# Input products of a four-layer graph network made four pairs of row blocks ahead of their use, with 14 more rows of partial sums in the first stage

**Trace summary.** How to read it: one execution, slowest core, us unless ns; L and a number is a source line. 1 busy time by engine, 2 the same in 40 slices (tenths; PEclk the granted TensorE clock), 3 DMA queues, 4 the chain that set the end, 5 groups by cost and what they waited for, 6 DMA issues and landing times.

```text
span 937.1 us, 11794 instructions
## 1 busy us (share of the span) xinstructions
PE 909.9 (97%) x4614; PEld 454.0 (48%) x4614; DVE 518.9 (55%) x1102; ACT 327.3 (35%) x455; POOL 145.7 (16%) x179
## 2 busy tenths in 40 slices
PE   4899999999999999999999999999999999999997
PEld 2455455445444454545545454554545444554544
DVE  4555444447898966675846346373655652333416
ACT  5777777743553222131312225142333410010101
POOL 2112222133223001020111021222110100000000
PEclk9999999999999999999999999999999999999999
DMA  9999999977775765634452376566565298666431
GB/s 369 388 376 378 380 376 379 389 248 278 288 254 200 299 225 218 252 123 170 154 223 95 128 276 221 180 227 203 181 223 158 58 319 318 181 214 190 161 109 45
DMA packets 83366, 221.48 MB, mean 236 GB/s; under 512 B 21360, under 2 KB 60784, under 8 KB 62832
## 3 DMA queue, kind: packets, MB, share of 16 engines
q1 hardware_dynamic: 73616, 183.52, 55.5%
q0 software_dynamic: 5888, 33.56, 9.3%
q10 hardware_dynamic: 3808, 3.67, 1.2%
HBM read 159.91 MB, written 56.62 MB: 231 GB/s over the span
## 4 chain that ended last, share of the span: by engine, by line
PE 70%; DMA 14%; DVE 7%; ACT 5%; issue 2%; POOL 1%; ACTq 0%; SPq 0%; DVEq 0%
PE bank L890 58%; DMA arena<-in_adj 13%; PE bank L840 7%; PE bank L718 4%; ACT field L954 3%; DMA field<-s_slabs 1%; DVE stats L1125 1%; DVE arena L1308 1%; ACT arena L1004 1%; DVE field L1358 1%; DVE arena L1379 1%; DVE field L1362 1%; DVE arena L1324 1%; POOL root L633 0%; ACT field L1019 0%
## 5 line engine op out<-in xcount | busy, mean ns | idle before, releaser
L890 PE MATMUL bank<-field 128*128 128x512 fp8e4 x2688 | 585.0, 379 | 2.1 <-DMA field<-s_slabs 1.0
L890 PEld LDWEIGHTS bank<-field 128*128 128x128 f16 x2688 | 262.5, 98 | 315.4 <-DMA field<-s_slabs 1.5
L718 PE MATMUL bank<-field 128*128 128x512 fp8e4 x1024 | 231.4, 384 | 1.1 <-DVE field L1172 1.1
L718 PEld LDWEIGHTS bank<-field 128*128 128x128 f16 x1024 | 101.0, 99 | 117.0 <-issue 5.0
L954 ACT ACTIVATE field<-arena,tiny 128x2048 fp8e4<-128x2048 f32 x64 | 128.1, 2001 | 50.8 <-DMA arena<-in_adj 50.7
L1411 DVE TENSOR_TENSOR arena<-bank,arena 128x512 f32<-128x512 f32 x48 | 32.9, 690 | 155.3 <-PE bank L890 108.5
L1058 ACT ACTIVATE arena<-arena,pooled_unit 128x512 f16<-128x512 f32 x47 | 32.6, 718 | 172.0 <-DVE arena L1411 107.8
L1050 ACT COPY arena<-bank 128x512 f32<-128x512 f32 x36 | 20.4, 582 | 186.8 <-PE bank L890 186.8
L1416 DVE SCALAR_TENSOR_TENSOR arena<-arena,pooled_unit 128x512 f16<-128x512 f32 x47 | 34.3, 751 | 65.6 <-ACT arena L1058 65.6
L1004 ACT ACTIVATE arena<-arena,ln_bias,ln_scale 128x256 f32<-128x256 f32 x88 | 45.6, 589 | 69.1 <-DVE ln_bias L1336 69.1
L840 PE MATMUL bank<-slots,arena 128*128 128x256 f16 x576 | 67.0, 273 | 0.7 <-DVE arena L1526 0.7
(11 more groups left out here) (112 smaller groups left out, 553.2 us busy)
## 6 DMA issues: line engine op xcount, KB each, us to landing
arena<-in_adj SPq DMA_DIRECT2D x64, 1024.0 KB, 6.9
field<-s_slabs SPq DMA_DIRECT2D x60, 1024.0 KB, 5.6
s_slabs<-field POOLq DMA_DIRECT2D x24, 1024.0 KB, 4.4
arena<-x_between_layers SPq DMA_DIRECT2D x24, 512.0 KB, 5.2
x_between_layers<-arena SPq DMA_DIRECT2D x22, 512.0 KB, 3.3
s_slabs<-field SPq DMA_DIRECT2D x4, 1024.0 KB, 5.0
raw_blocks<-field SPq DMA_DIRECT2D x4, 1024.0 KB, 9.4
field<-raw_blocks SPq DMA_DIRECT2D x4, 1024.0 KB, 6.5
```

What stands on the lines that cost most here:

```text
L718: done = nc.tensor.matmul(bank_[:, :], g[:, j, s, c * P:(c + 1) * P], columns(ch, j), start=(first and s == 0), stop=(last and s == 1))
L890: done = nc.tensor.matmul(bank[BANK_OF[k]][:, :], t_at(layer, b)[:, T_PLACE[k], q, h, :], rhs[:, CHUNKS[layer - 1][b] * CT + q, :], start= ...
```

**Timings so far.**

| what | value |
|---|---|
| median of 3 runs | 940.26 us (936.63 to 941.43) |
| the profiled execution | 939.1 us, span 937.1 us |
| PE busy | 909.9 us, 97% |
| DVE busy | 518.9 us, 55% |
| ACT busy | 327.3 us, 35% |
| POOL busy | 145.7 us, 16% |
| DMA moved | 221.48 MB, 236 GB/s on average |

**Computes.**

```python
def _layernorm(x, axis=-1, eps=1e-05):
    m = jnp.mean(x, axis=axis, keepdims=True)
    v = jnp.var(x, axis=axis, keepdims=True)
    return (x - m) / jnp.sqrt(v + eps)

def L0(x, adj, weightr, weightd, bias):
    A = adj + eye(4096)
    dinv = rsqrt(A.sum(axis=1))
    A = A * dinv[:, None] * dinv[None, :]
    h = concatenate([x[:2048] @ weightr, x[2048:] @ weightd])
    return leaky_relu(A @ h + bias, 0.01)
def L1(x, adj, W, b):      # a_norm from the plain row sums
    return (a_norm @ x) @ W.T + b
def L2(x, adj, W, b):      # adj + eye, column sums
    return tanh((A @ x) @ W.T + b)
def L3(x, adj, deg, W, b):
    return relu(((adj + eye) / deg @ x + x) @ W + b)

deg = maximum((adj != 0).sum(-1), 1.0)
for L in (L0, L1, L2, L3):     # x is 4096x256, adj 4096x4096 of zeros and ones, symmetric, ones on its diagonal
    x = x + L(maximum(_layernorm(x), 0.0), adj, ...)
```

**Change tried.** Pairs 0 to 4 go through transposes and input product before row block 2 is streamed, and from there the product of pair i + 4 is made behind row block 2i. Each product is copied from its bank into the g of the next pair, as f32 (`park_y0`), and g is made from there. The first two pairs of x and the input weights are loaded ahead of the adjacency matrix. The last 8 row blocks allow 8 steps of partial sums instead of 6, and four units of partial sums reach rows 20 and 22 instead of 18. The first row of slabs in layer 3 has its second slab load ahead of the store of x. The diff, cut:

```diff
+LEAD = 4
...
 UNITS = PARKED + ((7, 0, 2, 12), (7, 1, 4, 14), (6, 1, 4, 16), (6, 0, 6, 18), (5, 1, 6, 18), (5, 0, 6, 18),
-                  (4, 1, 6, 18), (4, 0, 6, 18), (3, 0, 0, 18), (3, 1, 0, 18))
+                  (4, 1, 6, 20), (4, 0, 6, 22), (3, 0, 0, 22), (3, 1, 0, 22))
...
-        while len(steps) < BURST and u < len(UNITS) and at < min(UNITS[u][3], there):
+        while len(steps) < (BURST if j < T - 2 * LEAD else BURST + 2) and u < len(UNITS) and at < min(UNITS[u][3], there):
...
-        x_pairs = slots[:, 1:3]
         park_y0 = slots[:, 0].rearrange("p a c -> p (a c)")
         w_in = slots[:, 3:5].rearrange("p w k n -> p (w k n)").bitcast(F16) \
             .rearrange("p (w s k n) -> p w s k n", w=2, s=2, k=KT)
-        hT = slots[:, 5].rearrange("p a c -> p (a c)").bitcast(F16) \
-            .rearrange("p (s k b n) -> p s k b n", s=2, k=KT, b=2)
+        def hT_of(i):
+
+            first = part(6 * CW, KT * C) if i == 1 else slots[:, 5].rearrange("p a c -> p (a c)")
+            return first.bitcast(F16).rearrange("p (s k b n) -> p s k b n", s=2, k=KT, b=2)
+
+        def x_pair(i):
+            return slots[:, 0 if i == 2 else 1 + i % 2]
+
+        def y0_parked_at(i):
+
+            return g[:, 2 * i + 2:2 * i + 4].rearrange("p j h c -> p (j h c)").bitcast(F32)
...
-            sp.dma_start(x_pairs[:, 0], x_in_pairs[0]).then_inc(x_pair_in[0], 16)
+            for i in range(2):
+                sp.dma_start(x_pair(i), x_in_pairs[i]).then_inc(x_pair_in[i], 16)
+            for i, w in enumerate((wr, wd)):
+                sp.dma_start(w_in_raw[:, i], w.rearrange("(k p) n -> p k n", p=P)).then_inc(w_in_loaded, 16)
             for k in range(2 * T):
                 if k >= STAGES:
                     sp.wait_ge(a8_made, k + 1 - STAGES)
                 sp.dma_start(stage[:, k % STAGES, :],
                              adj[(k // 2) * P:(k // 2 + 1) * P, (k % 2) * (N // 2):(k % 2 + 1) * (N // 2)]) \
                     .then_inc(stage_in[k % STAGES], 16)
-                if k == 0:
-                    for i, w in enumerate((wr, wd)):
-                        sp.dma_start(w_in_raw[:, i], w.rearrange("(k p) n -> p k n", p=P)).then_inc(w_in_loaded, 16)
-                if k == 2:
-                    sp.dma_start(x_pairs[:, 1], x_in_pairs[1]).then_inc(x_pair_in[1], 16)
+                if k == 1:
+                    sp.dma_start(x_pair(2), x_in_pairs[2]).then_inc(x_pair_in[2], 16)
+                if k in (2, 4):
+                    sp.wait_ge(hT_copied, 2)
+                    i = 3 if k == 2 else 4
+                    sp.dma_start(x_pair(i), x_in_pairs[i]).then_inc(x_pair_in[i % 2], 16)
...
                         load_diag_part(0)
+                    if layer == 3 and i == 0:
+                        more(1)
...
-            rsqrt_var(0)
+            pool.wait_ge(power_made, 1)
+            for i in range(3):
+                rsqrt_var(i)
+            pool.wait_ge(ident2_made, 1)
             for j in range(T):
-                if j > 0 and j % 2 == 0 and j // 2 + 1 < T // 2:
-                    rsqrt_var(j // 2 + 1)
+                if j > 2 and j % 2 == 0 and j // 2 + LEAD < T // 2:
+                    rsqrt_var(j // 2 + LEAD)
+                if j == 0:
+                    rsqrt_deg(0)
                 pool.wait_ge(a8_made, 2 * j + 2)
                 q = j % CT
                 at = a8[:, j % H // CT, j // H, j, q * P:(q + 1) * P]
                 pool.tensor_tensor(at, at, ident2[:, :], ALU.subtract, saturate=False).then_inc(diag_added, 1)
-                if j < 2 or j % 2:
+                if j % 2:
                     rsqrt_deg(j)
-                if j == 0:
-                    rsqrt_var(1)
+                if j in (0, 1, 3):
+                    rsqrt_var(3 + (j + 1) // 2)
...
                 pe.wait_ge(h_made, i + 1)
+                if i > 1:
+                    pe.wait_ge(y0_parked, 1 if i == 2 else i)
                 for k in range(KT):
                     for b in range(2):
-                        last = nc.tensor.transpose(input_bank[:, (k * 2 + b) * P:(k * 2 + b + 1) * P],
-                                                   x_pairs[:, i % 2, b, k * P:(k + 1) * P], ident[:, :])
+                        last = nc.tensor.transpose(bank_in(i)[:, (k * 2 + b) * P:(k * 2 + b + 1) * P],
+                                                   x_pair(i)[:, b, k * P:(k + 1) * P], ident[:, :])
...
             transpose_h(0)
+            transpose_h(1)
...
-            pe.wait_ge(w_in_made, 1)
             input_product(0)
-            for i in range(T // 2):
-                if i > 0:
-                    pe.wait_ge(g0_made, weighed(2 * i + 1))
-                    if i + 1 < T // 2:
-                        transpose_h(i + 1)
+            input_product(1)
+            pe.wait_ge(g0_made, weighed(0))
+            stream(0)
+            transpose_h(2)
+            input_product(2)
+            pe.wait_ge(g0_made, weighed(1))
+            stream(1)
+            transpose_h(3)
+            partial_burst(1, bursts[1])
+            input_product(3)
+            transpose_h(4)
+            input_product(4)
+            for i in range(1, T // 2):
+                pe.wait_ge(g0_made, weighed(2 * i + 1))
+                if 1 < i < T // 2 - LEAD:
+                    transpose_h(i + LEAD)
                 for b in range(2):
                     j = 2 * i + b
                     if j == T - 1:
                         break
-                    if i == 0:
-                        pe.wait_ge(g0_made, weighed(j))
-                        if b == 1:
-                            transpose_h(1)
                     stream(j)
+                    if j == 2:
+                        transpose_h(1 + LEAD)
                     if j == T - 2:
                         stream(T - 1)
                         pe.wait_ge(maxes_part_made, 2)
                         nc.tensor.transpose(input_bank[0:4, 0:P], maxes_part[:, :], ident[:, :]).then_inc(maxes_turned, 1)
                     partial_burst(j, bursts[j])
-                    if b == (i == 0) and i + 1 < T // 2:
-                        input_product(i + 1)
+                    if b == 0 and i + LEAD < T // 2:
+                        input_product(i + LEAD)
...
-                    if (c, j) in ((0, 22), (1, 26)):
+                    if (c, j) in ((0, 26), (1, 30)):
...
                 act.wait_ge(hT_done, i + 1)
-                if i > 0:
+                if i > 1:
                     act.wait_ge(y0_done, i)
-                nc.scalar.activation(hT[:, 0].rearrange("p k b n -> p (k b n)"), input_bank[:, :], ACT.Relu) \
+                nc.scalar.activation(hT_of(i)[:, 0].rearrange("p k b n -> p (k b n)"), bank_in(i)[:, :], ACT.Relu) \
                     .then_inc(hT_copied, 1)
-                if i + 2 < T // 2:
-                    act.dma_start(x_pairs[:, i % 2], x_in_pairs[i + 2]).then_inc(x_pair_in[i % 2], 16)
+                if 2 < i < T // 2 - 2:
+                    act.dma_start(x_pair(i + 2), x_in_pairs[i + 2]).then_inc(x_pair_in[i % 2], 16)

             act.wait_ge(tiny_made, 1)
+            act.wait_ge(ident_made, 1)
+            nc.scalar.activation(ident2[:, :], ident[:, :], ACT.Identity, bias=tiny[:, 0:1], scale=2.0, saturate=False) \
+                .then_inc(ident2_made, 1)
+            for i in range(2):
+                copy_hT(i)
             for j in range(T):
                 if j == T - CT:
                     act.wait_ge(partial_copied, last_parked + 1)
                 convert(j, 0)
                 convert(j, 1)
-                if j % 2 == 0:
-                    copy_hT(j // 2)
+                if 1 <= j <= 3:
+                    copy_hT(j + 1)
+                elif j % 2 == 0 and 1 + LEAD <= j // 2 + LEAD - 1 < T // 2:
+                    copy_hT(j // 2 + LEAD - 1)
...
+            def park_y0(i):
+
+                dve.wait_ge(y0_done, i + 1)
+                V.tensor_copy(y0_parked_at(i), bank_in(i)[:, :]).then_inc(y0_parked, 1)
...
+                if i < T // 2 - 1:
+                    dve.wait_ge(y0_parked, i + 1)
+                    y0 = y0_parked_at(i)
+                else:
+                    dve.wait_ge(y0_done, i + 1)
+                    y0 = input_bank
                 pair = g[:, 2 * i:2 * i + 2]
...
+            make_w_in(0)
+            lower_pair(1)
+            make_w_in(1)
+            var_pair(2)
+            weigh_degrees(0, 1)
+            park_y0(0)
+            weigh(0, 1)
+            scale_pair(2)
+            park_y0(1)
+            var_pair(3)
+            scale_pair(3)
+            lower_pair(2)
+            weigh_degrees(1, 1)
+            weigh(1, 1)
+            park_y0(2)
+            var_pair(4)
+            scale_pair(4)
+            lower_pair(3)
+            park_y0(3)
+            weigh_degrees(3, 2)
+            lower_pair(4)
+            weigh(3, 2)
+            park_y0(4)
+            var_pair(5)
+            scale_pair(5)
+            for i in range(1, T // 2):
```

(67 more changed lines are left out.)

30 lines of the change are left out of this document (19 added, 11 removed).

**After the run.** The kernel now needs 1.3% more time.

The changed kernel takes 952.19 us (949.91 to 954.84), the kernel before, run beside it, 938.96 us (936.63 to 941.43): a ratio of 1.0128, interval [1.0094, 1.0162]. The forecast was 937.8 us, with a range that ended at 941.5 us. The profiled executions are 939.1 us (span 937.1) and 949.9 us (span 947.9), so the traces explain 10.8 us, of the 13.2 us between the medians.

A forecast was written before the change was run, and what follows sets the result against it. The prediction took the DMA to bound the matrix stream, VectorE the turn from layer 0 to 1, then TensorE. Some 1.5 us from chunk 3 and up to 1.0 us from the slab: 940.3 - 2.5 = 937.8 us, range 932.5 to 941.5.

The forecast's parts named there:

- The DMA paces the stream, so the head start can't shorten it: Adjacency matrix stream: a head start of 4 to 5 us can't shorten a stage the DMA paces with the same bytes.
- the strongest way to the other side: Stream: copies into g and a megabyte of x and weights ahead delay g and stream end by 3 us, giving 943 us.
- its second half, the copies into g: Within the slower case: copies of 16 products into g cost VectorE some 11 us more.
- Three pairs of transposes and products fill TensorE's wait of 4.11 us at 32 us: Early stream: three pairs of transposes and products, about 2 us a pair, fill TensorE's 4.11 us wait.
- The 14 more rows ride in place of the last pairs' products: Late stream: 28 matmuls, 6.1 us, replace the last four pairs' products and transposes; last burst ends within 1 us of before.
- Fewer matmuls for chunk 3 bring VectorE 1.5 us: Behind the stream: 16 matmuls fewer before chunk 3, 3.5 us; VectorE had waited only 1.48 us, so some 1.5 us gained.
- The early slab saves up to 1.0 us: Layer 3: the slab it waited for, now loaded earlier, brings up to 1.0 us.

**Why the prediction was wrong.**

**The main cause.** The change delays the stream of the matrix at its start, puts more work between the end of the stream and the first transposes back, and holds a store in layer 3. In the traces of before and after the three are of about one size, 3.6, 3.5 and 3.7 us of the 10.8 us between the spans, with 0.1 us at the turn to layer 1 (rounded). In the medians, which are 13.2 us apart, the late stream is the largest: with the other two undone 6.6 us stay. About half of this was shown alone: in the kernel before, with nothing changed but that the second pair of x and both input weights (0.75 MB) are loaded ahead of the first half row block of the matrix, the time rose from 939.96 to 943.41 us (ratio 1.0043, interval [1.0024, 1.0061]); the conversions started 3.2 us late at the first and, in the trace of an execution 3.1 us above the median, 7.0 us late at the last.

**"The DMA paces the stream, so the head start can't shorten it": right, and read only to one side.** The DMA did stay the pace, 0.99 busy from 45 to 180 us before and after. A stage that the DMA paces can't be shortened by TensorE, but all that keeps the DMA from its work lengthens it. The forecast took equal bytes for an equal end. In fact the order of the first bytes decides when ScalarE frees the first of the three stage buffers (first conversion at 10.78 instead of 7.81 us, and at 6.5 us in two variants that load the matrix ahead of the weights) and so when the fourth half row block can be loaded; the seventh conversion came 5.1 us late, and the last 5.0 us. The step had been named as the strongest way to the other side, as a delay of the stream by 3 us, and was given too small a chance: 0.07 for slower by over 0.5%. Whether its second half, the copies into g, costs anything is not shown. The 15 copies took VectorE 10.3 us. In the changed kernel the distance is 5.1 us at the seventh conversion and 5.0 us at the last, but in three kernels with the same first loads and copies it grew from 5.0 to 5.4 us at the seventh to 6.6, 8.0 and 9.2 us at the last; in the kernel with the early loads and no copies it grew from 6.1 to 7.0 us, with 9.7 us in between.

**"Three pairs of transposes and products fill TensorE's wait of 4.11 us at 32 us": the wait went, others came.** From 23.0 to 51.7 us TensorE stood idle for 4.6 us before and for 6.9 us after, now in pieces of at most 1.6 us, nearly all for VectorE's transposed pairs, products and g. Up to 51.7 us it was busy for 33.6 us, before for 34.0: it had gained nothing. At the end of the stream TensorE waited 1.19 us for the last pair's g, and its stream of row block 30 began 3.6 us late. In a variant of the changed kernel with the matrix loaded first, in which SyncE's waits for transposed pairs made the last conversion 11.7 us late, the span grew by 11.7 us as well.

The Trainium skill, "DMA: Bandwidth & Descriptors", in the section on the anatomy of one DMA, says that "DMA engines do not wait on semaphores" and that any such wait is made by the issuing sequencer before it dispatches. The traces agree: in that variant a load of x that waited for a transposed pair on SyncE let the matrix loads behind it wait until 37.03 us, with the DMA engines 0.48 busy from 32 to 40 us, and in the changed kernel a slab's wait in layer 3 held two stores behind it until 751.27 us.

**"The 14 more rows ride in place of the last pairs' products": wrong.** The forecast had the last burst end within 1 us of where it did. Two steps more for each of the last eight row blocks are not two steps made: a burst ends where its unit ends, and row block 23 now makes only 2 and row block 28 only 6. Counted over the plan, 162 steps stood ahead of row block 30 before and 168 after; of the 14 new steps 8 lie behind the whole stream, 28 matmuls where 12 stood, 3.5 us. (The 28 matmuls of the new rows come to 6.0 us at 5.18/24 us each, not 6.1.) With the old plan put back the stretch from the last conversion to the transposes back fell from 16.87 to 13.62 us. All seven kernels with the old plan have 13.4 to 15.1 us there, the two with the new one 16.9 and 17.3.

**"Fewer matmuls for chunk 3 bring VectorE 1.5 us": brought, and lost again to TensorE's clock.** VectorE did find chunk 3 ready without the old wait, and the excess turned into idle time of TensorE, as said. But that idle time was not free: 3.09 us without matmuls ahead of chunk 6's transposes were followed by a granted clock of 0.50, TensorE's lower level of 1.2 GHz, from 276.4 to 282 us. It cost 0.9 us on these transposes and 2.0 us on the 54 matmuls of the last chunk, for which VectorE then waited 1.17 us. From the transposes back to layer 1 the changed kernel needs 95.19 us, the kernel before 95.08. The gain appears where the slow clock took less: in the kernel with only the slab order put back, TensorE stood idle for the same 3.09 us, lost 1.8 us behind it, VectorE waited for none of it, and the stretch took 93.98 us, 1.1 us less than before.

**"The early slab saves up to 1.0 us": the wrong sign.** The forecast looked at the slab and not at what its load is put ahead of. Its wait for a free slot held the store of x (at 751.27 us, against 721.06 before and 731.74 with the old order put back), and through the reload of x the slab after it. TensorE waited 3.07 instead of 1.02 us, and the 22 matmuls behind took 6.23 instead of 4.92 us, at a granted clock of 0.50 at their start. With only the old order put back in the changed kernel the time was 946.62 us (ratio 1.0059, interval [1.0031, 1.0087]) instead of 952.19 (1.0128, [1.0094, 1.0162]), and layer 1 to the end took 629.0 us instead of 633.1. Between two variants with the old plan of partial sums that differ only in this order, the new one cost only 2.0 us there (631.1 against 629.1 us).

**What stays open.** With the partial sums and the slab order of before, the lead still costs 6.6 us in the medians (947.17 us against 940.59; interval of the ratio [1.0033, 1.0102]). The early loads alone cost 3.5 us. Whether the rest is their effect too, the copies into g, the waits of ScalarE and SyncE, or only the spread of these runs, is not settled: a run in which ScalarE made no early copies had 942.95 us, but a last conversion that was 9.6 us late in its trace. There is one trace of each kernel, and the last conversions of kernels with the same start lie between 202.7 and 206.9 us. The cost of the 14 more rows rests on the traces: put back in the changed kernel, the old plan brought the median from 952.19 to 948.21 us with overlapping intervals; put back where the slab order was already the old one, it brought nothing (947.17 against 946.62 us).

**What to carry to other kernels.**

In a stage that the DMA paces, look at the first microseconds first: what stands ahead of the stream and when the first buffer comes free set how late the stream starts out, and none of the streams here that started late had made it up at its end. A transfer that must wait does not belong ahead of one that need not in the same queue; before one is moved up, list what is behind it. And count a change of plan in the plan, step by step, rather than by the limits it sets.

**What the runs showed of the hardware.**

The same start-up bytes in another order cost more than their own transfer: 0.75 MB ahead of the matrix are 2 us at 0.38 MB per us, but in the kernel before, with only these loads moved, the conversions came 3.2 us late at the first and 6.1 us at the seventh, as the DMA engines fell from 411 to 321 GB/s from 12 to 20 us.

TensorE's granted clock was 0.50, its lower level of 1.2 GHz, behind an idle time of 3.09 us: from 276.4 to 282 us, where 8 transposes and 54 matmuls took 3.0 us more than before (1.97 and 13.86 us against 1.04 and 11.82). The same idle time in another kernel was followed by a loss of 1.8 us (1.79 and 12.84 us). In layer 3 an idle time of 3.07 us was followed by 22 matmuls in 6.23 us, one of 1.02 us by 22 in 4.92 us.
